# Sparse attention: row sums, squared distances and totals as running sums of ScalarE activations

## The chip, the core and the metric

The kernel runs on one core of a Trainium2 chip. The metric is the device time of one execution in microseconds. The engines are named as the profile names them: PE (TensorE), DVE (VectorE), ACT (ScalarE), POOL (GpSimd), SP (SyncE). Each runs its own queue in order; they meet only at semaphores.

## The reference

Two layers, each an attention and an FFN, with a layer norm behind each of the four parts. The change touches the attention of the second layer: for each row the 32 largest scores are kept, divided by their sum and used to weigh `v`; the result is added to `x` and normalised.

```python
q = einsum('bse,fe->bsf', x, Wq) + bq      # k and v likewise; x is 4 x 1024 x 256
scores = einsum('bqe,bke->bqk', q, k)      # 1024 scores a row
topk_vals, topk_idx = lax.top_k(scores, 32)
sparse_scores = zeros_like(scores).at[b_idx, s_idx, topk_idx].set(topk_vals)
denom = sparse_scores.sum(axis=-1, keepdims=True) + 1e-10
attn = sparse_scores / denom
x = layernorm(x + einsum('bqk,bke->bqe', attn, v))
```

Behind it comes an FFN with blockwise 4-bit quantising of its inputs, weights and hidden values, and the last layer norm.

## The kernel before

Stages run one after the other: constants, linear attention, experts, combine, and last `stage_attention_and_ffn` (L1749), which holds the sparse attention and the second FFN. It works on 32 tiles (`NT`) of 128 rows and 256 columns. The order on each engine is written out by hand, in `slot(t)` and `last_slot()` for the attention and `one(t, ...)` for the FFN; semaphores with counted values join them.

For a tile t of the attention:

- PE computes 128 x 1024 scores (`score`, L2136); ACT copies them to `scores` (`keep_scores`, L2267).
- DVE finds the 32 largest in four rounds: `search` (L1861) finds the next eight and writes them to eight columns of `best32`, `remove` (L1868) sets them to the constant `GONE` in `scores_left`. `best32` has two halves, tile t uses half t % 2. The last removal of a tile increments `taken`.
- ACT's `mark` (L2273) waits for `taken` and turns the removed places into ones and the rest into zeros. POOL's `select` (L2083) multiplies that by the scores.
- PE's `weigh` (L2146) turns the selected scores and multiplies them with `v`; ACT copies in between (`turn`, L2278) and scales the product by 1/total (`weighed_share`, L2286).
- DVE's `total_of` (L1875) has three parts: the sum of the 32 values (L1879), the addition of 1e-10 (L1882), the reciprocal (L1887), written to `share1`.
- POOL's `residual` (L2066) adds `x`. DVE's `moments` (L1889) takes mean and variance of the row with `bn_stats` (L1892) and `bn_aggr` (L1897). POOL's `spread_attended` (L2072) makes the scale and the shift of them, in four small instructions; ACT's `normalise_attended` (L2293) applies them and increments `attended`.

The engines work on different tiles in a slot. In DVE's `slot(t)` (L2009) the rounds 0 and 1 of tile t alternate with the rounds 2 and 3 of tile t - 1, so the last instruction but one of the slot is the last removal of tile t - 1 (the addition of 1e-10 follows it). ACT's `slot(t)` (from L2313) does `mark(t-2)`, `keep_scores(t+1)`, `turn(t-2)`, `normalise_attended(t-3)`, `weighed_share(t-2)`, and in twelve slots the copy of an FFN weight. POOL's loop (L2116) does `residual(t-3)`, `select(t-2)`, `spread_attended(t-3)`. PE (L2251) does `score(t+2)`, `weigh(t-2)` and in twelve slots `turn_weight`. `last_slot` joins the attention to the FFN, whose first tiles are quantised there (`round_x`, L1913, `size_x`, L2358, `keep_x`, L2347); `weigh(31)` and the last two normalisations lie in the first rounds of the FFN.

Of the kernel before, what the change touches and what calls it, by code (L numbers as in the profile page):

```python
# [13 lines left out]
P = 128  # L14
# [17 lines left out]
TOPK = 32  # L32
# [1716 lines left out]
def stage_attention_and_ffn(nc, g):  # L1749
# [10 lines left out]
    with ExitStack() as ctx:  # L1760
# [26 lines left out]
        weighed, pre3 = sb("weighed", [P, DM]), sb("pre3", [P, DM])  # L1787
        stats3, mv3 = sb("stats3", [P, 6]), sb("mv3", [P, 2])
        vare3, rstd3, shift3 = sb("vare3", [P, 1]), sb("rstd3", [P, 1]), sb("shift3", [P, 1])
        minus_one, eps = sb("minus_one", [P, 1]), sb("eps3", [P, 1])  # L1790

# [26 lines left out]
        summed, shared, added = sem("summed3"), sem("shared3"), sem("added3")  # L1818
        stats_done, mv_done = sem("stats_done3"), sem("mv_done3")
        ln3_step, shift3_done, attended = sem("ln_step3"), sem("shift_done3"), sem("attended")  # L1820
# [24 lines left out]
        with nc.Block() as block:  # L1845
# [8 lines left out]
            def _(dve):  # L1854
# [6 lines left out]
                def search(t, r):  # L1861
                    if r == 0:
                        dve.wait_ge(scores_in, t + 1)
                    else:
                        dve.wait_ge(removed[t % 2], t // 2 * (ROUNDS - 1) + r)
                    nc.vector.max(eight(t, r), now(t, r)).then_inc(found[t % 2], 1)  # L1866
# [7 lines left out]

                def total_of(t, part):  # L1875
                    mine = total[:, t % 2:t % 2 + 1]
                    if part == 0:
                        dve.wait_ge(found[t % 2], t // 2 * ROUNDS + ROUNDS)
                        nc.vector.tensor_reduce(mine, best[:, t % 2, :], AX.X, ALU.add).then_inc(summed, 1)  # L1879
                    elif part == 1:  # L1880
                        dve.wait_ge(summed, t * 2 + 1)
                        nc.vector.tensor_scalar(mine, mine, 1e-10, None, ALU.add).then_inc(summed, 1)  # L1882
                    elif part == 2:
                        dve.wait_ge(summed, t * 2 + 2)
                        if t >= 2:
                            dve.wait_ge(out_free, t - 1)
                        nc.vector.reciprocal(share[:, t % 2:t % 2 + 1], mine).then_inc(shared, 1)  # L1887

                def moments(t, part):  # L1889
                    if part == 0:  # L1890
                        dve.wait_ge(added, t + 1)
                        nc.vector.bn_stats(stats3[:, :], pre3[:, :]).then_inc(stats_done, 1)  # L1892
                    elif part == 1:
                        dve.wait_ge(stats_done, t + 1)
                        if t:
                            dve.wait_ge(shift3_done, t)
                        nc.vector.bn_aggr(mv3[:, :], stats3[:, :]).then_inc(mv_done, 1)  # L1897

# [90 lines left out]
                def one(t, s, back, ahead):  # L1989

                    if back(5):
                        centre(t - 5, 1 - s)
                    for part in range(4):
                        if back(4):
                            finish(t - 4, s, part)
                        if ahead == 2:
                            round_x(t + 2, part)
                    silu_gate(t)
                    times_up(t)
                    if t in (0, 2):  # L2000

                        moments(NT - 2 + t // 2, 0)
                        moments(NT - 2 + t // 2, 1)
                    for part in range(4):
                        scale_h(t, s, part)
                        if part < 3 and ahead == 2:
                            round_x(t + 2, 4 + part)

                def slot(t):  # L2009
                    for r in range(2):  # L2010
                        search(t, r)
                        if r == 0 and t >= 2:
                            total_of(t - 2, 2)
                        if t >= 1:
                            search(t - 1, r + 2)
# [12 lines left out]
                def last_slot():  # L2028

                    last = NT - 1  # L2030
                    search(last, 2)
                    total_of(last - 1, 2)
                    dve.wait_ge(scored, NT)
# [3 lines left out]
                    remove(last, 2)  # L2037
                    moments(last - 2, 0)
                    round_x(0, 2)
                    round_x(0, 3)  # L2040
                    search(last, 3)
                    moments(last - 2, 1)
                    round_x(0, 4)
                    total_of(last, 0)
                    remove(last, 3)
                    round_x(0, 5)
                    round_x(0, 6)
                    total_of(last, 1)
                    for part in range(7):
                        round_x(1, part)  # L2050
                        if part == 0:
                            total_of(last, 2)

# [11 lines left out]
            def _(pool):  # L2065
                def residual(t):  # L2066
# [3 lines left out]
                                            ALU.add).then_inc(added, 1)  # L2070

                def spread_attended(t):  # L2072
                    pool.wait_ge(mv_done, t + 1)
                    pool.wait_ge(attended, t)
                    nc.gpsimd.tensor_tensor(vare3[:, :], mv3[:, 1:2], eps[:, :], ALU.add).then_inc(ln3_step, 1)
                    nc.gpsimd.tensor_tensor(shift3[:, :], mv3[:, 0:1], minus_one[:, :], ALU.mult).then_inc(ln3_step, 1)
# [4 lines left out]
                    nc.gpsimd.tensor_tensor(shift3[:, :], shift3[:, :], rstd3[:, :], ALU.mult).then_inc(shift3_done, 1)  # L2081

# [31 lines left out]
                nc.gpsimd.memset(eps[:, :], LN_EPS).then_inc(bias_set, 1)  # L2114
                pool.wait_ge(bias_set, 2)
# [6 lines left out]
                select(NT - 1)  # L2122
                residual(NT - 2)
                spread_attended(NT - 2)
                for t in range(NT):
                    one(t)
                    if t == 0:
                        residual(NT - 1)
                    if t == 2:
                        spread_attended(NT - 1)  # L2130
                for t in range(NT - 4, NT):
# [134 lines left out]
            def _(act):  # L2266
# [19 lines left out]
                def weighed_share(t):  # L2286
# [4 lines left out]
                                         scale=share[:, t % 2:t % 2 + 1]).then_inc(out_free, 1)  # L2291

                def normalise_attended(t):  # L2293
                    act.wait_ge(shift3_done, t + 1)
# [71 lines left out]
                def one(t, s, back, ahead):  # L2366
# [10 lines left out]
                    if t == 0:  # L2377
                        turn(NT - 1)
                        normalise_attended(NT - 2)
                    if back(2):  # L2380
                        keep(t - 2, s)
                    size_h(t, s)
                    if t == 0:
                        weighed_share(NT - 1)
                    if t == 3:
                        normalise_attended(NT - 1)

                act.wait_ge(bias_set, 2)
                keep_scores(0)
# [118 lines left out]
```

## Time and profile before

| what | us |
|---|---|
| median of 3 runs (1979.27 to 1980.67) | 1979.98 |
| the profiled execution | 1981.18 |
| its span, first to last instruction | 1979.3 |
| busy PE / DVE / ACT / POOL | 1768.4 / 1376.0 / 806.6 / 1114.3 |
| attention stage, first to last search | about 1361 to 1677 |

The page gives the span in parts: busy time by engine, the span in 40 slices, the DMA queues, the chain that ended last, and the costliest groups of instructions. The timeline gives single instructions with their start and duration, and in brackets how long the engine had been idle before one and what released it. An average over the whole span says little here, as the stages have different limits; the stage of the change has to be read by itself.

### The profile page before, as it was taken

The page shows a single profiled execution, that of the slowest core. Times are in us where ns is not written, and L with a number is a line of the kernel's source. Part 1 is how long each engine was busy: PE and PEld are TensorE (multiplying, and loading weights), DVE is VectorE, ACT ScalarE, POOL GpSimd, SP SyncE. Part 2 cuts the span into 40 slices and gives each one's busy share as a digit, 9 for nine tenths or more (in the row PEclk, how much of TensorE's full clock was granted, in tenths as well). Part 3 has the DMA queues.
Part 4 walks back from the last instruction along what each step waited for, and adds up shares of the span by engine and source line. Part 5 has one row for each costly group of instructions (what it writes and reads, how often), then busy time and mean ns, then how long its engine had stood idle before and what let it go on. Part 6 is the DMA issues. An engine that isn't in the chain of part 4 may idle for free. (4 is left out here: it accounts for less than half of the span.)

```text
span 1979.3 us, 31836 instructions
## 1 busy us (share of the span) xinstructions
PE 1768.4 (89%) x11034; PEld 1484.9 (75%) x11034; DVE 1376.0 (70%) x2968; ACT 806.6 (41%) x1340; POOL 1114.3 (56%) x824
## 2 busy tenths in 40 slices
PE   5999999999369999999999998588888886999997
PEld 4778777787369999999999998475555554666665
DVE  4676676766446666666666532676999999788885
ACT  4332332322046656666666411232444444344342
POOL 2444434553457877877787500760444444788886
PEclk9999999999679999999999999798999998999999
DMA  2001000110176566566656694320000000000000
GB/s 91 12 23 44 33 28 27 43 33 33 69 235 210 191 204 211 190 202 201 201 194 206 227 356 155 96 77 0 1 1 1 0 1 0 1 11 22 11 22 22
DMA packets 57593, 182.37 MB, mean 92 GB/s; under 512 B 6550, under 2 KB 35478, under 8 KB 42134
## 3 DMA queue, kind: packets, MB, share of 16 engines
q1 hardware_dynamic: 41622, 155.02, 23.3%
q0 software_dynamic: 6144, 16.79, 2.7%
q10 hardware_dynamic: 9728, 9.31, 1.3%
q8 instruction: 54, 0.88, 0.2%
q14 instruction: 45, 0.37, 0.1%
HBM read 157.89 MB, written 23.20 MB: 91 GB/s over the span
## 5 line engine op out<-in xcount | busy, mean ns | idle before, releaser
L1529 POOL TENSOR_TENSOR up_lo<-up_raw,up_hi 128x1024 fp32r<-128x1024 f32 x124 | 296.8, 2406 | 47.2 <-ACT up_hi L1303 46.0
L1536 POOL TENSOR_TENSOR down_lo<-down_raw,down_hi 128x2048 fp32r<-128x2048 f32 x31 | 143.6, 4633 | 100.2 <-ACT down_hi L1321 100.2
L1443 DVE SCALAR_TENSOR_TENSOR silu<-tanh,gate_ps 128x512 f32<-128x512 f32 x124 | 85.2, 687 | 159.6 <-ACT tanh L1352 159.6
L1213 PE MATMUL up_ps<-x_hi,up_hi 128*128 128x256 f32 x496 | 147.9, 298 | 9.1 <-DVE h_lo L1396 7.7
L1303 ACT CAST up_hi<-up_raw 128x1024 fp32r<-128x1024 f32 x124 | 131.1, 1058 | 41.2 <-DMA up_raw<-in_gupT 41.2
L1213 PE MATMUL gate_ps<-x_hi,up_hi 128*128 128x256 f32 x496 | 141.2, 285 | 6.8 <-issue 6.8
L1231 PE MATMUL y_ps<-down_hi,h_hi 128*128 128x256 f32 x496 | 143.4, 289 | 0.0
L1215 PE MATMUL up_ps<-x_lo,up_hi 128*128 128x256 f32 x496 | 141.3, 285 | 0.0
L1216 PE MATMUL up_ps<-x_hi,up_lo 128*128 128x256 f32 x496 | 141.3, 285 | 0.0
L1215 PE MATMUL gate_ps<-x_lo,up_hi 128*128 128x256 f32 x496 | 141.1, 284 | 0.0
L1216 PE MATMUL gate_ps<-x_hi,up_lo 128*128 128x256 f32 x496 | 140.8, 284 | 0.0
L1235 PE MATMUL y_ps<-down_hi,h_lo 128*128 128x256 f32 x496 | 140.8, 284 | 0.0
L1233 PE MATMUL y_ps<-down_lo,h_hi 128*128 128x256 f32 x496 | 140.7, 284 | 0.0
L2162 PE MATMUL out_ps<-v,keptT 128*128 128x256 f32 x512 | 124.1, 397 | 16.5 <-ACT keptT L2283 16.5
L2162 PEld LDWEIGHTS out_ps<-v,keptT 128*128 128x128 f32 x512 | 98.9, 198 | 36.7 <-issue 23.5
L1352 ACT ACTIVATE tanh<-gate_ps 128x512 f32<-128x512 f32 x124 | 74.2, 599 | 114.2 <-PE gate_ps L1216 114.2
L1872 DVE MATCH_REPLACE8 scores_left<-best,scores_left 128x1024 f32<-128x1024 f32 x96 | 116.1, 1210 | 0.0
L2141 PE MATMUL score_ps<-k,q 128*128 128x512 f32 x256 | 114.8, 594 | 1.1 <-PEq L1586 1.1
L1866 DVE MAX8 best<-scores_left 128x8 f32<-128x1024 f32 x96 | 113.6, 1210 | 0.0
L1448 DVE SCALAR_TENSOR_TENSOR up_ps<-silu,up_ps 128x512 f32<-128x512 f32 x124 | 86.3, 696 | 38.1 <-PE up_ps L1216 35.1
L1213 PEld LDWEIGHTS up_ps<-x_hi,up_hi 128*128 128x128 f32 x496 | 95.7, 193 | 20.7 <-DVE h_lo L1396 18.9
L1213 PEld LDWEIGHTS gate_ps<-x_hi,up_hi 128*128 128x128 f32 x496 | 96.0, 194 | 7.2 <-issue 7.2
(371 smaller groups left out, 5266.5 us busy)
## 6 DMA issues: line engine op xcount, KB each, us to landing
up_raw<-in_gupT SPq DMA_DIRECT2D x68, 1024.0 KB, 5.5
down_raw<-in_downT SPq DMA_DIRECT2D x34, 1024.0 KB, 5.0
xs<-dispatch SPq DMA_DIRECT2D x31, 256.0 KB, 2.7
expert_out<-y_out ACTq DMA_DIRECT2D x31, 256.0 KB, 4.8
up_one<-in_gupT SPq DMA_DIRECT2D x6, 1024.0 KB, 6.7
up_two<-in_gupT SPq DMA_DIRECT2D x6, 1024.0 KB, 7.5
xT<-in_xT SPq DMA_DIRECT2D x8, 512.0 KB, 3.6
xin<-in_x SPq DMA_DIRECT2D x8, 512.0 KB, 3.7
```

Source lines behind the costliest of these rows:

```text
L1213: nc.tensor.matmul(out, up_hi[:, m, cols], x_hi[:, d, :], start=(d == 0), stop=False)
L1215: nc.tensor.matmul(out, up_hi[:, m, cols], x_lo[:, d, :], start=False, stop=False)
L1216: mm = nc.tensor.matmul(out, up_lo[:, m, cols], x_hi[:, d, :], start=False, stop=(d == KD - 1))
L1231: nc.tensor.matmul(out, h_hi[:, m, cols], down_hi[:, m, :], start=(m == 0), stop=False)
L1233: nc.tensor.matmul(out, h_hi[:, m, cols], down_lo[:, m, :], start=False, stop=False)
L1235: mm = nc.tensor.matmul(out, h_lo[:, m, cols], down_hi[:, m, :], start=False, stop=(m == NMF - 1))
L1303: nc.scalar.copy(up_hi[:, n * G:(n + 1) * G, :], up_raw[:, n * G * PIECE:(n + 1) * G * PIECE].rearrange("p (m n) -> p m n", m=G)).then_inc ...
L1529: nc.gpsimd.tensor_tensor(up_lo[:, tiles, :], up_raw[:, n * G * PIECE:(n + 1) * G * PIECE].rearrange("p (m n) -> p m n", m=G), up_hi[:, ti ...
L1536: nc.gpsimd.tensor_tensor(down_lo[:, :, :], down_raw[:, :].rearrange("p (m n) -> p m n", m=NMF), down_hi[:, :, :].bitcast(F32), ALU.subtra ...
L1872: nc.vector.match_replace(out=left[:, t % 3, :], in_to_replace=eight(t, r), in_values=now(t, r), imm_value=GONE).then_inc(taken if r == RO ...
L2141: mm = nc.tensor.matmul(score_ps[t % 2][:, half * 512:(half + 1) * 512], g.q[:, d, t, :], g.k[:, d, t % B, half * 512:(half + 1) * 512], s ...
L2162: mm = nc.tensor.matmul(out_ps[:, 0:DM], keptT[:, n, :], g.v[:, n * B + t % B, :], start=(n == 0), stop=(n == NC - 1))
```

## The change

`total_of` on DVE is split up: the sum of the 32 values becomes an ACT activation with a running sum (Identity with `accum_out`), the addition of 1e-10 goes to POOL (`bound`), the reciprocal stays on DVE (`share_of`), behind the search of round 1. `moments` on DVE is gone: ACT sums the row (`add_up`), POOL makes minus the mean of it (`centre_attended`), ACT sums the squared distances (`add_squares`, Square with the mean as its bias), and POOL scales, adds the epsilon, takes the power and multiplies. DVE's first search of a tile gets a wait for the total of the tile that used the same half of `best32`.

```diff
 def search(t, r):                                  # DVE
     if r == 0:
         dve.wait_ge(scores_in, t + 1)
+        if t >= 2:
+            dve.wait_ge(summed, t * 2 - 3)
...
-def total_of(t, part): ...                         # DVE, three parts
-def moments(t, part): ...                          # DVE, bn_stats and bn_aggr
+def share_of(t):                                   # DVE
+    dve.wait_ge(summed, t * 2 + 2)
+    if t >= 2:
+        dve.wait_ge(out_free, t - 1)
+    nc.vector.reciprocal(share[:, t % 2:t % 2 + 1], total[:, t % 2:t % 2 + 1]).then_inc(shared, 1)
...
 def slot(t):                                       # DVE
     for r in range(2):
         search(t, r)
-        if r == 0 and t >= 2:
-            total_of(t - 2, 2)
         if t >= 1:
             search(t - 1, r + 2)
-        if r == 1 and t >= 3:
-            moments(t - 3, 1)
+        if r == 1 and t >= 2:
+            share_of(t - 2)
         remove(t, r)
         if t >= 1:
-            if r == 1:
-                total_of(t - 1, 0)
             remove(t - 1, r + 2)
-            if r == 1:
-                total_of(t - 1, 1)
-        if r == 0 and t >= 3:
-            moments(t - 3, 0)
...
+def centre_attended(t):                            # POOL
+    pool.wait_ge(rows_summed, t + 1)
+    pool.wait_ge(attended, t)
+    nc.gpsimd.tensor_tensor(off_mean[:, :], row_sum[:, :], minus_part[:, :], ALU.mult).then_inc(centred, 1)
...
 def spread_attended(t):                            # POOL
-    pool.wait_ge(mv_done, t + 1)
...
+    pool.wait_ge(squared, t + 1)
+    pool.wait_ge(centred, t + 1)
+    nc.gpsimd.tensor_tensor(vare3[:, :], square_sum[:, :], part_of[:, :], ALU.mult).then_inc(ln3_step, 1)
+    pool.wait_ge(ln3_step, t * 3 + 1)
+    nc.gpsimd.tensor_tensor(vare3[:, :], vare3[:, :], eps[:, :], ALU.add).then_inc(ln3_step, 1)
...
+def bound(t):                                      # POOL
+    pool.wait_ge(summed, t * 2 + 1)
+    mine = total[:, t % 2:t % 2 + 1]
+    nc.gpsimd.tensor_tensor(mine, mine, small[:, :], ALU.add).then_inc(summed, 1)
...
 for t in range(2, NT + 1):                         # POOL
     if t >= 3:
         residual(t - 3)
     select(t - 2)
+    bound(t - 2)
     if t >= 3:
+        centre_attended(t - 3)
         spread_attended(t - 3)
...
+def total_of(t):                                   # ACT
+    act.wait_ge(found[t % 2], t // 2 * ROUNDS + ROUNDS)
+    act.wait_ge(summed, t * 2)
+    if t >= 2:
+        act.wait_ge(shared, t - 1)
+    nc.scalar.activation(best_copy[:, :], best[:, t % 2, :], ACT.Identity,
+                         accum_out=total[:, t % 2:t % 2 + 1]).then_inc(summed, 1)
+
+def add_up(t):                                     # ACT
+    act.wait_ge(added, t + 1)
...
+    nc.scalar.activation(squares3[:, :], pre3[:, :], ACT.Identity,
+                         accum_out=row_sum[:, :]).then_inc(rows_summed, 1)
+
+def add_squares(t):                                # ACT
+    act.wait_ge(centred, t + 1)
...
+    nc.scalar.activation(squares3[:, :], pre3[:, :], ACT.Square, bias=off_mean[:, :],
+                         accum_out=square_sum[:, :]).then_inc(squared, 1)
...
 def slot(t):                                       # ACT
     if t >= 2:
         mark(t - 2)
+        total_of(t - 2)
+    if t >= 3:
+        add_up(t - 3)
     if t + 1 < NT:
         keep_scores(t + 1)
     if t >= 2:
         turn(t - 2)
     if t >= 3:
+        add_squares(t - 3)
         normalise_attended(t - 3)
     if t >= 2:
         weighed_share(t - 2)
...
 def last_slot():                                   # ACT
     act.wait_ge(scored, NT)
     mark(NT - 2)
+    total_of(NT - 2)
+    add_up(NT - 3)
     size_x(0)
     turn(NT - 2)
     mark(NT - 1)
+    total_of(NT - 1)
+    add_squares(NT - 3)
     normalise_attended(NT - 3)
     size_x(1)
     weighed_share(NT - 2)
     keep_x(0, 0)
+    add_up(NT - 2)
```

`last_slot` on DVE loses `moments` and keeps `share_of(30)` behind the search of round 3 and `share_of(31)` behind both roundings; the FFN's rounds 0 and 2 lose `moments` on DVE and get `add_squares(30)`, `add_up(31)` and, in round 3, `add_squares(31)` on ACT. POOL sets three more constants at the start.

## Rows read from the trace of the kernel before

**Rows 1.** The page, part 4: the chain that ended last, by engine and line.
```profile
DVE scores_left L1872 6%; DVE best L1866 6%; PE y_ps L2231 4%; PE gate_ps L2208 4%; PE up_ps L2208 4%; PE turnh_ps L2219 1%; PE out_ps L2162 1%; PE turnh_ps L2196 0%; POOL scores_left L2086 0%; DVE share L1887 0%; DVE total L1882 0%; PE score_ps L2141 0%; DVE stats L1892 0%; DVE total L1879 0%; PE turn_ps L2155 0%
```

**Rows 2.** Table by stretches: length, busy us of PE, PEld, DVE, ACT, POOL; PE clock; DMA.
```profile
1632.42:1642.31 9.89, 8.46 (x34) 5.46 (x33) 9.89 (x20) 4.10 (x6) 4.21 (x7) 1.00 0.00 0
...
1652.20:1662.09 9.89, 5.86 (x24) 4.76 (x24) 9.89 (x20) 3.74 (x5) 4.08 (x6) 0.83 0.00 1
```

**Rows 3.** Timeline of DVE (start, duration, instruction, idle before): first search of six slots.
```profile
1361.28 1.23 DVE L1866 MAX8 best<-scores 128x8 f32<-128x1024 f32 x1 [10.78 <-ACT scores L2271]
...
1366.33 1.22 DVE L1866 MAX8 best<-scores 128x8 f32<-128x1024 f32 x1
...
1375.76 1.22 DVE L1866 MAX8 best<-scores 128x8 f32<-128x1024 f32 x1
...
1385.25 1.22 DVE L1866 MAX8 best<-scores 128x8 f32<-128x1024 f32 x1
...
1642.31 1.22 DVE L1866 MAX8 best<-scores 128x8 f32<-128x1024 f32 x1
...
1652.19 1.22 DVE L1866 MAX8 best<-scores 128x8 f32<-128x1024 f32 x1
```

**Rows 4.** Timeline of DVE, within a slot.
```profile
1641.12 1.21 DVE L1872 MATCH_REPLACE8 scores_left<-best,scores_left 128x1024 f32<-128x1024 f32 x1
1642.24 0.15 DVE L1882 TENSOR_SCALAR total<-total 128x1 f32<-128x1 f32 x1
...
1650.84 0.18 DVE L1879 TENSOR_REDUCE total<-best 128x1 f32<-128x32 f32 x1
1650.94 0.08 DVE L1872 MATCH_VALUE_LOAD scores_left<-best,scores_left 128x8 f32 x1
```

**Rows 5.** Timeline of ACT: the first scores, one slot, and a mark followed directly.
```profile
1360.23 1.01 ACT L2271 COPY scores<-score_ps 128x1024 f32<-128x1024 f32 x1 [4.08 <-PE score_ps L2141]
...
1641.72 0.45 ACT L2290 ACTIVATE weighed<-out_ps,share 128x256 f32<-128x256 f32 x1
1642.37 1.15 ACT L2275 ACTIVATE scores_left<-scores_left,minus_one 128x1024 f32<-128x1024 f32 x1 [0.19 <-DVE scores_left L1872]
1646.04 1.01 ACT L2271 COPY scores<-score_ps 128x1024 f32<-128x1024 f32 x1 [2.52 <-POOL scores_left L2086]
...
1679.20 1.15 ACT L2275 ACTIVATE scores_left<-scores_left,minus_one 128x1024 f32<-128x1024 f32 x1
1680.25 0.59 ACT L2295 ACTIVATE rows<-pre,shift,rstd 128x256 f32<-128x256 f32 x1
```

**Rows 6.** Timeline of POOL: first and last step of the chain from moments to shift.
```profile
1649.84 0.19 POOL L2075 TENSOR_TENSOR vare<-mv,eps 128x1 f32<-128x1 f32 x1 [3.89 <-DVE mv L1897]
...
1650.88 0.19 POOL L2081 TENSOR_TENSOR shift<-shift,rstd 128x1 f32<-128x1 f32 x1
```

**Rows 7.** Timeline of PE: the product with v, with and without scores around it.
```profile
1647.68 3.69 PE L2162 MATMUL out_ps<-v,keptT 128*128 128x256 f32 x16 [0.58 <-ACT keptT L2283]
...
1657.56 4.90 PE L2162 MATMUL out_ps<-v,keptT 128*128 128x256 f32 x16 [0.35 <-ACT keptT L2283]
```

**Rows 8.** Groups of ACT instructions, shapes apart (busy us, mean ns, idle before).
```profile
L702 ACT ACTIVATE expl<-shifted 128x32 f32<-128x32 f32 x8 | 1.8, 229 | 21.3 <-DVE shifted L848 21.3
...
L200 ACT ACT_TABLE_LOAD x1 | 1.3, 1283 | 0.8 <-PEq L2500 0.8
...
L210 ACT ACTIVATE k_decay<-lng,left 128x8 f32<-128x8 f32 x1 | 0.3, 286 | 0.0
```

**Rows 9.** Timelines of DVE and PE at the hand-over to the FFN.
```profile
1670.78 1.21 DVE L1872 MATCH_REPLACE8 scores_left<-best,scores_left 128x1024 f32<-128x1024 f32 x1
...
1677.87 1.21 DVE L1872 MATCH_REPLACE8 scores_left<-best,scores_left 128x1024 f32<-128x1024 f32 x1
...
1684.05 2.63 PE L2208 MATMUL gate_ps<-gateT,xqT 128*128 128x352 f32 x8 [0.61 <-ACT xqT L2351]
...
1706.54 0.42 DVE L1892 BATCH_NORM_STATS2 stats<-pre 128x6 f32<-128x256 f32 x1
```

More of the change, by code:

```diff
@@ L1787, in stage_attention_and_ffn @@
         weighed, pre3 = sb("weighed", [P, DM]), sb("pre3", [P, DM])
-        stats3, mv3 = sb("stats3", [P, 6]), sb("mv3", [P, 2])
+        squares3, row_sum, off_mean, square_sum = sb("squares3", [P, DM]), sb("row_sum", [P, 1]), sb("off_mean", [P, 1]), sb("square_sum", [P, 1])
+        best_copy = sb("best_copy", [P, TOPK])
         vare3, rstd3, shift3 = sb("vare3", [P, 1]), sb("rstd3", [P, 1]), sb("shift3", [P, 1])
-        minus_one, eps = sb("minus_one", [P, 1]), sb("eps3", [P, 1])
+        minus_one, eps, small = sb("minus_one", [P, 1]), sb("eps3", [P, 1]), sb("small3", [P, 1])
+        minus_part, part_of = sb("minus_part", [P, 1]), sb("part_of", [P, 1])
         with ExitStack() as banks:
@@ L1818, in stage_attention_and_ffn @@
         summed, shared, added = sem("summed3"), sem("shared3"), sem("added3")
-        stats_done, mv_done = sem("stats_done3"), sem("mv_done3")
+        rows_summed, centred, squared = sem("rows_summed"), sem("centred3"), sem("squared3")
         ln3_step, shift3_done, attended = sem("ln_step3"), sem("shift_done3"), sem("attended")
@@ L1873, in remove @@
                                             imm_value=GONE).then_inc(taken if r == ROUNDS - 1 else removed[t % 2], 1)
[L1875 to L1897, printed above, removed]
+                def share_of(t):
[3 more added lines that the diff above has]
+                    nc.vector.reciprocal(share[:, t % 2:t % 2 + 1], total[:, t % 2:t % 2 + 1]).then_inc(shared, 1)
                 def scaled(part, src, a, scale, over, cols):
@@ L1999, in one @@
                     times_up(t)
-                    if t in (0, 2):
-                        moments(NT - 2 + t // 2, 0)
-                        moments(NT - 2 + t // 2, 1)
                     for part in range(4):
@@ L2031, in last_slot @@
                     search(last, 2)
-                    total_of(last - 1, 2)
                     dve.wait_ge(scored, NT)
@@ L2037, in last_slot @@
                     remove(last, 2)
-                    moments(last - 2, 0)
                     round_x(0, 2)
@@ L2041, in last_slot @@
                     search(last, 3)
-                    moments(last - 2, 1)
+                    share_of(last - 1)
                     round_x(0, 4)
-                    total_of(last, 0)
                     remove(last, 3)
-                    round_x(0, 5)
-                    round_x(0, 6)
-                    total_of(last, 1)
+                    for part in (5, 6):
+                        round_x(0, part)
                     for part in range(7):
                         round_x(1, part)
-                        if part == 0:
-                            total_of(last, 2)
+                    share_of(last)
                 for t in range(NT):
@@ L2070, in residual @@
                                             ALU.add).then_inc(added, 1)
+                def centre_attended(t):
+                    pool.wait_ge(rows_summed, t + 1)
+                    pool.wait_ge(attended, t)
+                    nc.gpsimd.tensor_tensor(off_mean[:, :], row_sum[:, :], minus_part[:, :], ALU.mult).then_inc(centred, 1)
                 def spread_attended(t):
-                    pool.wait_ge(mv_done, t + 1)
-                    pool.wait_ge(attended, t)
-                    nc.gpsimd.tensor_tensor(vare3[:, :], mv3[:, 1:2], eps[:, :], ALU.add).then_inc(ln3_step, 1)
-                    nc.gpsimd.tensor_tensor(shift3[:, :], mv3[:, 0:1], minus_one[:, :], ALU.mult).then_inc(ln3_step, 1)
+                    pool.wait_ge(squared, t + 1)
[3 more added lines that the diff above has]
+                    nc.gpsimd.tensor_tensor(vare3[:, :], vare3[:, :], eps[:, :], ALU.add).then_inc(ln3_step, 1)
                     pool.wait_ge(ln3_step, t * 3 + 2)
@@ L2080, in spread_attended @@
                     pool.wait_ge(ln3_step, t * 3 + 3)
-                    nc.gpsimd.tensor_tensor(shift3[:, :], shift3[:, :], rstd3[:, :], ALU.mult).then_inc(shift3_done, 1)
+                    nc.gpsimd.tensor_tensor(shift3[:, :], off_mean[:, :], rstd3[:, :], ALU.mult).then_inc(shift3_done, 1)
+                def bound(t):
+                    pool.wait_ge(summed, t * 2 + 1)
+                    mine = total[:, t % 2:t % 2 + 1]
+                    nc.gpsimd.tensor_tensor(mine, mine, small[:, :], ALU.add).then_inc(summed, 1)
                 def select(t):
@@ L2114, in _ @@
                 nc.gpsimd.memset(eps[:, :], LN_EPS).then_inc(bias_set, 1)
-                pool.wait_ge(bias_set, 2)
+                nc.gpsimd.memset(small[:, :], 1e-10).then_inc(bias_set, 1)
+                nc.gpsimd.memset(minus_part[:, :], -1.0 / DM).then_inc(bias_set, 1)
+                nc.gpsimd.memset(part_of[:, :], 1.0 / DM).then_inc(bias_set, 1)
+                pool.wait_ge(bias_set, 5)
                 for t in range(2, NT + 1):
@@ L2119, in _ @@
                     select(t - 2)
+                    bound(t - 2)
                     if t >= 3:
+                        centre_attended(t - 3)
                         spread_attended(t - 3)
                 select(NT - 1)
+                bound(NT - 1)
                 residual(NT - 2)
+                centre_attended(NT - 2)
                 spread_attended(NT - 2)
@@ L2129, in _ @@
                     if t == 2:
+                        centre_attended(NT - 1)
                         spread_attended(NT - 1)
@@ L2291, in weighed_share @@
                                          scale=share[:, t % 2:t % 2 + 1]).then_inc(out_free, 1)
+                def total_of(t):
[7 more added lines that the diff above has]
+                    act.wait_ge(added, t + 1)
+                    if t:
+                        act.wait_ge(centred, t)
+                        act.wait_ge(squared, t)
+                    nc.scalar.activation(squares3[:, :], pre3[:, :], ACT.Identity,
+                                         accum_out=row_sum[:, :]).then_inc(rows_summed, 1)
+                def add_squares(t):
+                    act.wait_ge(centred, t + 1)
+                    act.wait_ge(rows_summed, t + 1)
+                    if t:
+                        act.wait_ge(ln3_step, t * 3)
+                    nc.scalar.activation(squares3[:, :], pre3[:, :], ACT.Square, bias=off_mean[:, :],
+                                         accum_out=square_sum[:, :]).then_inc(squared, 1)
                 def normalise_attended(t):
@@ L2378, in one @@
                         turn(NT - 1)
+                        add_squares(NT - 2)
                         normalise_attended(NT - 2)
@@ L2384, in one @@
                         weighed_share(NT - 1)
+                    if t == 2:
+                        add_up(NT - 1)
                     if t == 3:
+                        add_squares(NT - 1)
                         normalise_attended(NT - 1)
-                act.wait_ge(bias_set, 2)
+                act.wait_ge(bias_set, 5)
                 keep_scores(0)
```

## The prediction

> **What bounds the kernel now.** I read the page first. Its chain of work that ended last spends its DVE share on two lines, the removals of L1872 and the searches of L1866 [rows 1]. Both belong to the sparse attention, so only that stretch has to be costed closely. The table by stretches then shows, for one slot of that stage, 9.89 us of DVE work in 9.89 us, with ACT busy for 4.10 and POOL for 4.21 [rows 2]. DVE is the bound there, and what is removed from its queue is worth its full issue time.
>
> The DVE timeline gives the slot. I mark slots by the search that reads `scores`, the first instruction of each. From 1642.31 to 1652.19 it is 9.88 us. Slot 1 takes 1375.76 - 1366.33 = 9.43 us, slot 2 takes 1385.25 - 1375.76 = 9.49 us [rows 3]. Slot 1 holds only the eight big instructions, the reduction and the 1e-10 addition; slot 2 adds the reciprocal; from slot 3 on the two moments are there too. One instruction starts before the one ahead has ended, so I count from start to start and not by durations.
>
> **What is removed from DVE.** Slot 3 and later against slot 2: 9.88 - 9.49, and with the rounding 0.39 to 0.40 us, is what `bn_stats` and `bn_aggr` cost. The addition takes 0.07 us (1642.24 to 1642.31) and the reduction 0.10 us (1650.84 to 1650.94) [rows 3, 4]. That is 0.57 us in each of the 29 slots from 3 to 31, and 0.17 us in slots 1 and 2: 16.5 + 0.3 = 16.8 us. The reciprocal stays and only moves within its slot. Alone this would make a slot of 9.32 us.
>
> **What is added to DVE: one wait.** The first search of tile t (from t = 2) now waits for `summed` >= 2t - 3, and that value exists only once ACT's `total_of(t - 2)` is done, because both use the same half of `best32`. In ACT's queue `total_of(t - 2)` stands behind `mark(t - 2)`, and `mark(t - 2)` waits for `taken`, the last removal of tile t - 2. That removal is the last instruction of DVE's slot t - 1, and the waiting search is the next one on DVE. So in every slot from 2 to 31, 30 in all, DVE stands still from the end of its last removal until ACT has seen it, marked 1024 columns and summed 32. Behind the waiting search the whole queue of DVE is held, since it runs in order.
>
> The terms, from the removal's end at 1641.12 + 1.21 = 1642.33:
> - until mark starts: 0.04 us (1642.37, and the view names DVE as its releaser) [rows 4, 5];
> - mark until the next ACT instruction can start: 1.05 us, from 1679.20 to 1680.25, where another activation follows a mark directly [rows 5];
> - the sum of 32 columns with its accumulator, A: not in this trace. The nearest row without an accumulator is an activation of 128x32 at 0.229 us [rows 8]; this is the low end, since at least one whole activation is there. If the accumulator has to be read out by an instruction of its own, two short ones in sequence cost at most 2 x 0.286 = 0.57 us by the dearest short row [rows 8]; this is the high end. I take the middle, 0.40 us;
> - ACT's end to the search's start: 1360.23 + 1.01 = 1361.24 to 1361.28, 0.04 us [rows 3, 5];
> - the overlap that DVE loses: next to a removal the following instruction starts before its end. 1641.12 to 1642.24 is 1.12 us, the duration 1.21: 0.09 us [rows 4].
>
> Together 0.04 + 1.05 + 0.40 + 0.04 + 0.09 = 1.62 us for each slot, with 1.45 and 1.79 us at the ends of A. Times 30: 48.6 us (43.5 to 53.7). The new slot is 9.32 + 1.62 = 10.94 us.
>
> **ACT's other additions.** In a slot, `add_up` follows `total_of` about 1.5 us after the removal's end, and takes about 0.6 us (0.45 us for 256 columns without an accumulator [rows 5], the rest an allowance for it). Behind it `keep_scores` waits for POOL's selection anyway: ACT is idle for 2.52 us there now [rows 5]. `add_squares` follows the second `keptT` copy, about 5.7 us after the removal's end, and takes about 0.7 us with its accumulator; POOL's chain behind it goes from 1649.84 to 1651.07, 1.23 us now [rows 6], and about 1.4 us with one more dependent step; `normalise_attended` then ends near 8.5 us. `weighed_share` behind it needs PE's product, which ends at 1647.68 + 3.69 = 1651.37, 9.04 us after 1642.33 [rows 7]. So this cover is there with some 0.5 us to spare. ACT is through with `weighed_share` (0.45 us) at 9.6 us, and with the weight copies of twelve slots at about 10.4 us, ahead of the next removal's end at 10.94 us. Without the stall, in a slot of 9.32 us, that cover would be gone and ACT would be the late one; that matters for the experiments, not for this sum. I price both at nothing.
>
> **POOL's additions.** The three more memsets at the start lie before the first scores. `bound` and `centre_attended` stand behind the selection, in the gap of 3.89 us in which POOL now waits for DVE's `mv` [rows 6]. `share_of(t - 2)` on DVE needs `bound(t - 2)` at about 4 us and asks for it at about 8.4 us. Price: nothing.
>
> **The hand-over to the FFN.** In `last_slot` nothing waits for `summed` before a search, and DVE loses 0.5 us of small work. Now the first FFN product starts at 1684.05, 12.1 us after the last removal of tile 30 (1670.78 + 1.21 = 1671.99) [rows 9]. In the new order the last removal of tile 31 ends 7.1 us after tile 30's now (1677.87 + 1.21 = 1679.08) [rows 9], and 6.6 without the small work. Behind it stand `mark(31)`, `total_of(31)`, `add_squares(29)`, POOL's chain, `normalise_attended(29)` `size_x(1)` and `weighed_share(30)`, and then the copy that releases the product: about 6.6 + 1.05 + 0.4 + 0.6 + 1.4 + 0.6 + 0.3 + 0.4 + 0.4 = 11.75 us, most of them estimates from durations. That is a gain of 0.4 us, with 0 and 1 us as its ends. In the FFN the statistics at t = 0 lie beside a wait for PE; those at t = 2 (1706.54, 0.42 us) lie beside no idle time of DVE, which is late there [rows 9], a gain of 0.4 us. `add_squares(31)` and its chain hold POOL and ACT up by about 1.1 us at t = 3; PE is late there, not they. Sum: -0.8 us.
>
> **Sum.** 48.6 - 16.8 - 0.8 = +31.0 us. The profiled execution took 1981.18 us around a span of 1979.3; it would take 2012.2. It stands 1.2 us above the median of the runs, 1979.98, so the median becomes 2011.0. With A at its ends: 2005.9 and 2016.1.
>
> **A rule against the change.** An activation of 32 columns takes 0.229 us on ACT [rows 8], DVE's reduction of 32 columns 0.18 us [rows 4]. The Trainium skill (ScalarE: Activation LUTs, Rules for kernel authors) says additions belong on VectorE, and has about 0.3 us plus 0.83 ns per element for an activation with a pointer bias. By that price 32 columns are an estimated 0.33 us, and the sum would be 2 us below mine. By durations alone the rule speaks against the move but decides nothing, as ACT has the idle time; the order of the waits decides.
>
> **Rivals.**
> 1. The wait costs nothing or little, and the kernel is faster. Its place is the first search of each slot; it decides at a stall of 17.6 / 30 = 0.59 us. Below that the change gains, at zero 1979.98 - 17.6 = 1962.4 us. For it: DVE's small work is really removed. Against it: mark alone takes 1.05 us after the removal, by its rows [rows 5], so more than 0.59 us passes before the sum can even start. It can only hold if I read the order of the two queues wrongly. 0.04.
> 2. A longer slot gives PE more idle time and a lower clock. In a slot without scores the granted clock was 0.83 instead of 1.00 [rows 2], and the product took 4.90 us instead of 3.69, 1.33 times as long [rows 7]. The 8.46 us of PE work in a slot [rows 2] would become 11.2, and with the 0.6 us that PE waits for the first `keptT` copy PE would be the bound at 11.8 us: 0.8 us a slot above mine, 30 times, some 2035 us. Against it: the slot with the low clock held 5.86 us of PE work in 9.89, or 59%; the new one would hold 8.46 in 10.94, or 77%. 0.06.
> 3. The accumulator costs more than any short row, or Square needs a table of its own. Loads of a table take 1.283 us and are rows of their own; the first is at a line of the constants, and none is in the attention stage [rows 8]. With A at 1 us: 18 us more, 2029 us. 0.06.
> 4. My forecast, 0.84.
>
> **How the numbers follow.** The range joins the ends of A, 2005.9 and 2016.1, with 4 us below and 6 above for the hand-over (1 us), 0.03 us of reading error in each slot's stall and saving (2 us together), and the nearer parts of rivals 2 and 3: 2002 to 2022. About 0.2% (4 us) is what a measurement of this kernel can tell from no change. Faster by over that: 0.04 (rival 1); within it: 0.01; slower: 0.95.
>
> **What would show it.** In the changed kernel the DVE timeline should have eight big instructions and one reciprocal in a slot, then a gap of about 1.6 us before the search that reads `scores`, released by ACT's sum, 30 times and some 46 us in all (the lost overlap is no part of the gap); slots of 10.9 us; mark 0.04 us after the last removal; ACT idle before `keep_scores` and before the weighed share. If the gap is there but of another size, A is wrong. If the gap is missing, the forecast is wrong from its root. If mark starts later than the removal's end, rival 2 or a late ACT has come in.

## The result and the profile after

The changed kernel took 2014.76 us (median of 4 runs, 2012.44 to 2015.6) beside 1979.62 us for the kernel before: 1.0174 times as long, with a 95% interval of 1.0162 to 1.0186. The forecast was 2011.0 us with a range of 2002 to 2022. The span of the profiled execution went from 1979.3 to 2012.6 us.

The page gives DVE less work than before (1376.0 us then) and ACT more (806.6 then):

```profile
PE 1780.6 (88%) x11034; PEld 1493.7 (74%) x11034; DVE 1362.4 (68%) x2840; ACT 847.1 (42%) x1532; POOL 1125.3 (56%) x891
```

DVE's timeline of one slot, against [rows 3, 4] (start, duration, instruction, idle time before it and its releaser):

```profile
1648.39 1.21 DVE L1876 MATCH_REPLACE8 scores_left<-best,scores_left 128x1024 f32<-128x1024 f32 x1
1651.10 1.23 DVE L1870 MAX8 best<-scores 128x8 f32<-128x1024 f32 x1 [1.50 <-ACT best_copy L2286]
...
1658.01 0.14 DVE L1883 RECIPROCAL share<-total 128x1 f32<-128x1 f32 x1
...
1662.03 1.23 DVE L1870 MAX8 best<-scores 128x8 f32<-128x1024 f32 x1 [1.50 <-ACT best_copy L2286]
```

The slot is 1662.03 - 1651.10 = 10.93 us; it was 9.88, and 10.94 was forecast. The small work is gone but for the reciprocal, and the search that reads `scores` now has idle time before it. The releaser is ACT's sum. ACT's timeline shows what that sum stood behind:

```profile
1649.63 1.15 ACT L2263 ACTIVATE scores_left<-scores_left,minus_one 128x1024 f32<-128x1024 f32 x1 [1.42 <-DVE scores_left L1876]
1650.69 0.21 ACT L2286 ACTIVATE best_copy<-best 128x32 f32<-128x32 f32 x1
1650.81 0.19 ACT L2286 ACTIVATION_READ_ACCUMULATOR best_copy<-best 128x1 f32 x1
1650.90 0.40 ACT L2294 ACTIVATE squares<-pre 128x256 f32<-128x256 f32 x1
```

The removal ends at 1649.60, mark starts at 1649.63, the sum at 1650.69; its accumulator is read out by 1651.00, and the search starts at 1651.10. ACT itself had waited 1.42 us for the removal: the engine is free, it is only asked at the last moment. The waits of the stage, summed (us in total, times, longest):

```profile
DVE best L1870 <- ACT best_copy L2286: 46.5, 30, 2.0
```

**The ledger.** From the first search of slot 1 to that of slot 31 the stage took 329.50 us (1365.47 to 1694.97) and 1662.08 - 1366.33 = 295.75 before: +33.75. From there to the first FFN product it took 21.44 against 21.97: -0.53. From that product to the end of the span 296.19 against 295.25: +0.94. The stages ahead of slot 1 ended 0.86 earlier, which the change does not touch. The four make +33.3, the difference of the spans.

### The profile page after: what moved, and what is told of

Same layout as the page of the kernel before. It is cut to its first block and busy times, and to the rows that moved or that the text cites. A ratio compares the mean times of both kernels' runs of the same rounds, so it can differ in the third digit from the quotient of the medians.

```text
span 2012.6 us, 32093 instructions
## 1 busy us (share of the span) xinstructions
PE 1780.6 (88%) x11034; PEld 1493.7 (74%) x11034; DVE 1362.4 (68%) x2840; ACT 847.1 (42%) x1532; POOL 1125.3 (56%) x891
## 5 line engine op out<-in xcount | busy, mean ns | idle before, releaser
L2150 PE MATMUL out_ps<-v,keptT 128*128 128x256 f32 x512 | 135.0, 423 | 15.4 <-ACT keptT L2271 15.4
L2150 PEld LDWEIGHTS out_ps<-v,keptT 128*128 128x128 f32 x512 | 106.7, 214 | 39.1 <-issue 22.7
L2066 POOL TENSOR_TENSOR scores_left<-scores_left,scores 128x1024 f32<-128x1024 f32 x32 | 75.2, 2349 | 61.6 <-ACT scores_left L2263 61.6
```

Source lines behind the costliest of these rows:

```text
L2150: mm = nc.tensor.matmul(out_ps[:, 0:DM], keptT[:, n, :], g.v[:, n * B + t % B, :], start=(n == 0), stop=(n == NC - 1))
```

## Experiments

The theory: the cost is the order removal, mark, sum, search, in which each step waits for the one before on another engine, and nothing else. The main rival: the moved work itself, by ACT's load, by contention or by a lower clock of PE. Two kernels split the change, one took only the wait, one took the wait away by memory, and three changed only the order on ACT. The last three runs follow up what was left over: PE's waits in the FFN, and ACT's loop from one mark to the next.

**The wait alone.** The kernel before, nothing moved:

```diff
     if r == 0:
         dve.wait_ge(scores_in, t + 1)
+        if t >= 2:
+            dve.wait_ge(marked, t - 1)
```

> The kernel before with one wait more: from tile 2 on, DVE's first search of tile t waits until ACT has marked tile t-2. No work is moved. Theory (the order removal, mark, sum, search is the cost): a gap of 0.03 + 1.15 + 0.10 = 1.28 us before 30 searches, each slot 1.28 + 0.09 - 0.07 = 1.30 us longer (the addition of 1e-10 hides in the gap), 39 us in all, about 2019 us. Rival (the moved work on ACT and POOL, or a lower clock that comes with it, is the cost): nothing is moved, so about 1980 us.

Measured: 2018.95 us, 1.0199 times the kernel before (1.0182 to 1.0216). Its slots are 11.20 us (1599.20 to 1610.40), and 11.24 to 11.64 us with a weight copy:

```profile
1599.20 1.23 DVE L1868 MAX8 best<-scores 128x8 f32<-128x1024 f32 x1 [1.22 <-ACT scores_left L2277]
...
1610.40 1.23 DVE L1868 MAX8 best<-scores 128x8 f32<-128x1024 f32 x1 [1.22 <-ACT scores_left L2277]
```

One wait costs 39 us, with no work moved. The rival's 1980 us is out. The table by stretches gives 14 of the 29 slots from slot 2 on a granted clock of 0.85 or below, against 3 in the kernel before. So the lower clock too comes with the longer slots, and needs none of the moved work.

**The totals alone.** In the changed kernel `bn_stats` and `bn_aggr` are back on DVE, `add_up`, `centre_attended` and `add_squares` are gone; `total_of` on ACT, `bound` on POOL and the wait stay.

> Only the totals are moved to ACT and POOL, with the wait that goes with them; the moments stay on DVE as in the kernel before. Theory: 30 x 1.59 us of stall less 31 x 0.17 us of small work, +42 us, about 2022 us, slower than the whole change. Rival (moved work): a part of the moved work, so less than the whole change costs, below 2010 us.

Measured: 2024.84 us, 1.0225 (1.0208 to 1.0242), so slower than the whole change although less is moved. Most slots are 11.32 us, with the same gap of 1.50 us; 9.34 + 0.40 + 1.59 = 11.33. In the twelve slots with a weight copy ACT's mark came later too. There the gap was 1.63 to 1.71 us in eleven, and 2.97 us in one, in which PE's product took 6.74 us. All gaps together are 48.1 us, 3.1 more than thirty of 1.50: that is the size of what the time lies above the expected 2022 us.

**The moments alone.** The other half: totals on DVE, moments on ACT and POOL, no new wait.

```diff
     if r == 0:
         dve.wait_ge(scores_in, t + 1)
-        if t >= 2:
-            dve.wait_ge(summed, t * 2 - 3)
```

(and `total_of` in its three parts on DVE as in the kernel before, without `total_of` on ACT and `bound` on POOL)

> Only the moments are moved to ACT and POOL; the totals stay on DVE, and DVE's search has no new wait. Theory: DVE's slot falls to 9.49 us where ACT keeps up; ACT's own loop from mark to the next mark is 9.00 us to PE's product and 0.42 us behind it, and longer by 0.3 to 0.5 us in the twelve slots with a weight copy. 17 slots gain 0.40 us, 12 gain about 0; the FFN gives back about 1 us: about 1973 us, no gap on DVE before the search. Rival (moved work): two of the three activations are there with their accumulators, so slower than 1980 us.

Measured: 1974.96 us, 0.9975 (0.9963 to 0.9988). Slots are 9.49 to 9.50 us throughout:

```profile
1583.78 1.23 DVE L1868 MAX8 best<-scores 128x8 f32<-128x1024 f32 x1
...
1593.27 1.23 DVE L1868 MAX8 best<-scores 128x8 f32<-128x1024 f32 x1
```

So in the stage two of the three moved sums, with their accumulators, gain what they take off DVE, also in the slots with a weight copy, where I had expected nothing. There ACT's marks are 9.76 to 9.85 us apart: ACT falls behind, but DVE's slots stay at 9.49 us. Up to slot 31 the stage gains 11.0 us (284.77 against 295.75 from the first search of slot 1), and the kernel only 4.6. From slot 31 to the first FFN product it took 25.96 against 21.97 us, and from there to the end 297.50 against 295.25.

**The wait taken away by memory.** All moved work stays; `best32` has three parts:

```diff
-        best = sb("best32", [P, 2, TOPK])
+        best = sb("best32", [P, 3, TOPK])
...
-                        if t >= 2:
-                            dve.wait_ge(summed, t * 2 - 3)
+                        if t >= 3:
+                            dve.wait_ge(summed, t * 2 - 5)
```

> The changed kernel with best32 in three parts instead of two, so that DVE's first search of tile t waits for the total of tile t-3. All moved work stays where the change put it. Theory: the stall is gone, DVE's small work is gone, the bound becomes ACT's loop through PE's product, 9.42 us, and about 9.85 us with a weight copy: 17 x 0.47 + 12 x 0.05 = 8.6 us below the kernel before, less 1 us in the FFN, about 1972 us. Rival (moved work or clock): stays near 2014 us.

Measured: 1974.90 us, 0.9977 (0.9967 to 0.9987). Slots are 9.34 us at first, 9.75 to 9.83 from slot 11 to 18 (weight copies), and 9.40 or 9.41 behind them. ACT's timeline shows the new bound, the loop from mark to mark with PE's product in it:

```profile
1589.06 1.14 ACT L2263 ACTIVATE scores_left<-scores_left,minus_one 128x1024 f32<-128x1024 f32 x1
...
1598.10 0.47 ACT L2278 ACTIVATE weighed<-out_ps,share 128x256 f32<-128x256 f32 x1 [0.82 <-PE out_ps L2150]
1598.47 1.14 ACT L2263 ACTIVATE scores_left<-scores_left,minus_one 128x1024 f32<-128x1024 f32 x1
```

The mark has no idle time before it: it starts as soon as `weighed_share` allows, 9.41 us after the last one. The stage gained 11.0 us up to slot 31 (289.79 against 300.80 us from the first search), and the kernel only 4.7. From the start of slot 31 to the first FFN product it took 25.88 us, and 21.97 before. Once PE has no scores left its granted clock is lower (0.81 from 1661.03 to 1677.57), its product takes 4.98 us, and the loop is 10.4 us for the last tiles, however fast DVE is. The FFN took 297.53 us, 2.3 more than before; the runs with the loop cut show where that lies.

```profile
1659.95 1.42 PE L2143 MATMUL turn_ps<-ident,scores_left 128*128 128x128 f32 x8 [4.02 <-POOL scores_left L2066]
1661.38 4.98 PE L2150 MATMUL out_ps<-v,keptT 128*128 128x256 f32 x16
1670.38 1.61 PE L2143 MATMUL turn_ps<-ident,scores_left 128*128 128x128 f32 x8 [4.02 <-POOL scores_left L2066]
```

**One more sum behind mark.** Only the order on ACT:

```diff
                         mark(t - 2)
-                        total_of(t - 2)
                     if t >= 3:
                         add_up(t - 3)
+                    if t >= 2:
+                        total_of(t - 2)
```

> The changed kernel with add_up ahead of total_of on ACT, so that one more activation with its accumulator stands between mark and the sum for which DVE waits. No work is added. Theory: the gap before DVE's first search grows from 1.50 by the 0.40 us that add_up holds ACT, to 1.90 us, in the 29 slots from 3 on: +11.6 us on 2014.8, about 2026 us. If the wait were not what ends last in a slot, the order of two ACT instructions would change nothing: about 2015 us.

Measured: 2025.53 us, 1.0230 (1.0213 to 1.0247), with slots of 11.33 us:

```profile
1567.41 1.23 DVE L1870 MAX8 best<-scores 128x8 f32<-128x1024 f32 x1 [1.90 <-ACT best_copy L2286]
...
1578.74 1.23 DVE L1870 MAX8 best<-scores 128x8 f32<-128x1024 f32 x1 [1.89 <-ACT best_copy L2286]
```

What stands between mark and the sum passes into every slot in full.

**The sum ahead of mark.**

```diff
-                        mark(t - 2)
                         total_of(t - 2)
+                        mark(t - 2)
```

> The changed kernel with total_of ahead of mark on ACT. The sum no longer stands behind the last removal, but it now stands inside the loop from mark through PE's product to the next mark. Theory: the loop is 9.00 + 0.04 + 0.38 + 0.21 = 9.63 us, and about 9.98 us with a weight copy; DVE's gap shrinks to about 0.3 us: 17 x 0.26 - 12 x 0.09 = 3.3 us below the kernel before in the stage, of which the end of the stage gives back some: 1977 to 1981 us. If ACT's load and not the order of its queue were the cause, it would stay near 2015 us.

Measured: 1982.42 us, 1.0009 (0.9999 to 1.0018). Two instructions exchanged on ACT are worth 32 us. The slots are as expected, 9.61 to 9.70 us and 9.96 to 10.04 with a weight copy. Slots 2 and 30 took 11.33 and 11.40 us, at the run-in and the end of the loop; I had allowed too little for that, and the time is 1 us above the expected stretch.

**The sum a slot earlier.** `best32` keeps two parts, the wait stays:

```diff
                         mark(t - 2)
-                        total_of(t - 2)
...
                         normalise_attended(t - 3)
+                    if t >= 1:
+                        total_of(t - 1)
                     if t >= 2:
                         weighed_share(t - 2)
```

(`last_slot` on ACT loses its `total_of(30)`, which now lies in slot 31)

> The changed kernel with total_of(t-1) ahead of weighed_share(t-2) in ACT's slot t, where ACT waits for PE's product. best32 keeps its two parts and DVE keeps its wait. Theory: the sum is ready before the search asks for it, so there is no gap; the bound is the loop from mark to mark, 9.42 us and 9.77 us with a weight copy, as with three parts of best32: about 1975 us. Rival (the wait itself, or the moved work, costs): near 2015 us.

Measured: 1975.62 us, 0.9975 (0.9965 to 0.9986); slots 9.41 us, and 9.77 with a weight copy. From the trace: DVE still stood 0.33 us in those, since ACT was late as a whole. The wait costs nothing where the sum is early; it is the same result as with three parts.

**The last tile's steps a round later** in the FFN:

```diff
                     if t == 2:                          # POOL
                         centre_attended(NT - 1)
+                    if t == 3:
                         spread_attended(NT - 1)
...
                         add_squares(NT - 1)             # ACT, at t == 3
+                    if t == 4:
                         normalise_attended(NT - 1)
```

> The changed kernel with the last tile's steps in the FFN one round later: POOL's spread_attended(31) behind its round 3, ACT's normalise_attended(31) at the end of round 4. Theory: PE's waits for the xqT copy in rounds 3 and 4, 0.20 and 1.04 us, come from ACT and POOL being held up by add_squares(31) and the chain behind it, and go: from the first gate product to the end of the span 1.2 us less (596.19 - 1.2). Rival: they come from another place and stay. By its time alone this run can't tell the two apart; the trace does.

Measured: 2014.29 us in a single run, which by itself says nothing. (The 596.19 of the expectation stands for the 296.19 us of the ledger.) PE's timeline in the changed kernel has two waits there that the kernel before has not:

```profile
1741.42 0.44 PE L2184 MATMUL turnh_ps<-ident,xq 128*128 128x128 f32 x2 [0.67 <-DVE xq L1920]
...
1744.43 0.85 PE L2207 MATMUL turnh_ps<-ident,hq 128*128 128x128 f32 x6 [0.20 <-ACT xqT L2372]
...
1754.26 0.84 PE L2207 MATMUL turnh_ps<-ident,hq 128*128 128x128 f32 x6 [1.04 <-ACT xqT L2372]
```

With the steps a round later only the wait of 0.20 us is left, and from the first gate product to the end it took 2012.5 - 1717.12 = 295.38 us, 0.81 us less:

```profile
1745.14 0.85 PE L2208 MATMUL turnh_ps<-ident,hq 128*128 128x128 f32 x6 [0.20 <-ACT xqT L2373]
```

So the 1.04 us came from the chain of the last tile. The 0.20 us did not; `add_up(31)` ahead of that round's tanh is left as its likely cause, and that was not tried.

**The loop cut.** The sums stay where the change moved them; the order on ACT and POOL is another:

```diff
 def slot(t):                                       # ACT
     if t >= 2:
         mark(t - 2)
-        total_of(t - 2)
     if t >= 3:
-        add_up(t - 3)
+        weighed_share(t - 3)
+    if FIRST_W <= t - 1 < FIRST_W + NW:
+        keep_weight(t - 1 - FIRST_W)
     if t + 1 < NT:
         keep_scores(t + 1)
     if t >= 2:
         turn(t - 2)
     if t >= 3:
+        add_up(t - 3)
         add_squares(t - 3)
+    if t >= 1:
+        total_of(t - 1)
+    if t >= 3:
         normalise_attended(t - 3)
-    if t >= 2:
-        weighed_share(t - 2)
-    if FIRST_W <= t < FIRST_W + NW:
-        keep_weight(t - FIRST_W)
...
 for t in range(2, NT + 1):                         # POOL
-    if t >= 3:
-        residual(t - 3)
     select(t - 2)
     bound(t - 2)
     if t >= 3:
+        residual(t - 3)
         centre_attended(t - 3)
```

(`last_slot` on ACT likewise begins with `mark(30)`, `weighed_share(29)`, and has `add_up(29)` behind `turn(30)`)

> The moved sums as in the changed kernel, in another order on ACT and POOL: mark(t-2), weighed_share(t-3), the weight copy, keep_scores, turn, add_up(t-3), add_squares(t-3), total_of(t-1), normalise_attended(t-3); POOL selects before it adds the residual. The sum for which DVE waits is a slot early, and mark no longer stands behind PE's product. Theory: DVE's small work was worth its issue time all along and only the order on ACT hid it: slots of 9.34 us in all 30, no gap, mark 0.04 us behind the last removal; 30 x 0.55 = 16.4 us below the kernel before in the stage, at its end nothing given back, 1.2 us more in the FFN: about 1965 us. Rival (PE has become the bound at 8.97 us of work and its waits, or ACT's chain of sums, about 9.2 us long, is late): slots of 9.5 us or more, about 1970 us or above.

Measured: 1964.40 us, 0.9919 (0.9906 to 0.9933), faster than both kernels. All slots from slot 2 on are 9.34 us:

```profile
1570.98 1.24 DVE L1870 MAX8 best<-scores 128x8 f32<-128x1024 f32 x1
...
1580.32 1.24 DVE L1870 MAX8 best<-scores 128x8 f32<-128x1024 f32 x1
```

ACT's mark starts 0.04 us after the last removal (1569.85 + 1.23 = 1571.08), and the weighed share behind it waits for nothing:

```profile
1571.12 1.15 ACT L2262 ACTIVATE scores_left<-scores_left,minus_one 128x1024 f32<-128x1024 f32 x1 [0.30 <-DVE scores_left L1876]
1572.17 0.46 ACT L2277 ACTIVATE weighed<-out_ps,share 128x256 f32<-128x256 f32 x1
```

From slot 31's start to the first FFN product it took 1666.63 - 1645.71 = 20.92 us, so the 3.9 us that three parts of `best32` had given back at the end are gone with the loop. The order of the weighed share, of the sums and of POOL's residual were changed together here; what each is worth alone was not tried.

The stage up to slot 31 gained 15.6 us, 16.4 expected. The FFN took 297.27 us, 2.0 more than before where I had expected 1.2. PE's wait for the `xqT` copy is 1.07 us of that. The rest is in the last rounds: in the last 20.2 us of the span the granted clock is 0.73 (0.87 in the kernel before and in the changed one), and PE's next to last product takes 4.82 us, where it took 3.74 in the changed kernel:

```profile
1949.20 4.82 PE L2218 MATMUL y_ps<-w_downT,hqT 128*128 128x256 f32 x12
```

Why the clock is lower there the runs don't show. It is 0.73 or 0.74 in six other runs too, with e8_totals_only, one of the slowest, among them, so it does not simply go with a shorter stage.

**Both together.**

> As e9_loop_cut, and the last tile's steps in the FFN one round later as in e7_last_tile_later. Theory: 0.8 us less than e9_loop_cut from the first gate product to the end of the span, the 1.04 us wait of PE in round 4 being gone; the medians are too near each other to tell apart.

Measured: 1963.44 us, 0.9918 (0.9904 to 0.9932). The two can't be told apart by time, as expected. From the first gate product to the end it took 1960.2 - 1663.92 = 296.28 us, and 1963.9 - 1666.63 = 297.27 without it: 0.99 us less. The wait of 1.07 us is gone, and that product at the end took 0.22 us longer (5.04 us).

## Why the forecast held, and where it was off

**The stall (forecast 1.62 us a slot, measured 1.59).** The step stands. It is a gap of 1.50 us and 0.09 us of lost overlap. Of its terms, mark's start (0.03 for 0.04) and mark's length (1.06 for 1.05) fitted. A was 0.31 us (1650.69 to 1651.00), where I took the middle of my bounds, 0.40. The way from ACT's end to the search was 0.10 us, where the row from the first scores had given 0.04. The two errors (0.09 too much, 0.06 too little) hide each other for the most part; that the stall came out within 0.03 us is in part luck. The groups of ACT instructions give the parts of A:

```profile
L2286 ACT ACTIVATE best_copy<-best 128x32 f32<-128x32 f32 x32 | 6.9, 214 | 0.0
...
L2286 ACT ACTIVATION_READ_ACCUMULATOR best_copy<-best 128x1 f32 x32 | 6.0, 188 | 0.0
```

The readout is an instruction of its own, and starts 0.12 us after the activation. The Trainium skill (ScalarE: Activation LUTs, What ACT_TABLE_LOAD costs) has 186 ns and 0.833 ns a column where scale and bias are immediates, an estimated 213 ns here; the trace agrees at 214. I had used its figure for a pointer bias.

**The slot without the stall (forecast 9.32 us, measured 9.34).** e9_loop_cut shows it bare. DVE's small work was worth 0.55 us a slot (9.89 to 9.34) rather than 0.57.

**Cover on ACT and POOL.** Priced at nothing; right in most slots, wrong in six. There the gap was 1.64 to 2.02 us in place of 1.50, 1.6 us in all. This was rival 2 in a small part: the table by stretches (length, busy us of PE, PEld, DVE, ACT, POOL; PE clock; DMA) gives a lower granted clock for such a slot, and the product with v took 5.38 us in all six (3.69 in [rows 7]). Behind it came the weighed share, in two of the six a weight copy, and mark was late. In two more slots, at 0.84, the product took 4.89 and 4.80 us and mark was in time. The stretches shown are cut every 10.93 us; the slot itself goes from 1463.93 to 1475.37.

```profile
1463.77:1474.70 10.93, 8.55 (x34) 6.13 (x33) 9.43 (x13) 5.05 (x12) 4.41 (x8) 0.84 0.01 1
1474.70:1485.63 10.93, 9.72 (x40) 6.12 (x39) 9.44 (x13) 5.66 (x14) 4.50 (x8) 1.00 0.00 0
```

```profile
1467.78 5.38 PE L2150 MATMUL out_ps<-v,keptT 128*128 128x256 f32 x16 [0.59 <-ACT keptT L2271]
```

```profile
1475.37 1.23 DVE L1870 MAX8 best<-scores 128x8 f32<-128x1024 f32 x1 [2.00 <-ACT best_copy L2286]
```

As a bound of every slot rival 2 is out: the slots around it had a clock of 1.00 and 10.93 us.

**The hand-over (forecast -0.8 us in all, measured +0.9).** This is the part that missed. Its gain of 0.4 us ahead of the first product did not come: the product started 12.0 us after the last removal of tile 30 (1703.20 + 1.21 = 1704.41 to 1716.41), not 11.75. ACT's steps were in time (mark(31) 6.57 us after that removal, 6.6 forecast), but PE's product took 5.57 us where it had taken 4.63, at a granted clock of 0.72 in that stretch (0.86 in the kernel before), and ACT's weighed share waited 0.43 us for it:

```profile
1704.41:1716.41 12.00, 7.67 (x26) 6.18 (x26) 9.79 (x23) 6.84 (x17) 6.09 (x9) 0.72 0.00 0
```

In the kernel before:

```profile
1678.59 4.63 PE L2162 MATMUL out_ps<-v,keptT 128*128 128x256 f32 x16
```

In the changed kernel:

```profile
1710.02 5.57 PE L2150 MATMUL out_ps<-v,keptT 128*128 128x256 f32 x16
1715.42 0.38 PE L2184 MATMUL turnh_ps<-ident,xq 128*128 128x128 f32 x2
1716.41 2.63 PE L2196 MATMUL gate_ps<-gateT,xqT 128*128 128x352 f32 x8 [0.61 <-ACT xqT L2372]
```

In the FFN the gain of 0.4 us from the removed moments came (1716.41 to 1741.42 is 25.01 us, 25.42 before), but the sentence that POOL's and ACT's delay of 1.1 us at t = 3 lies beside PE's work was wrong: PE waited 1.04 us for the `xqT` copy behind it, shown by e7_last_tile_later.

**Rivals.** Rival 1 (no cost from the wait) fell with e1_wait_only: the wait alone is worth 39 us. Its point of decision, 0.59 us, is passed by mark alone. Rival 3: the accumulator was cheaper than my middle value, and no table load appeared in the attention.

**The sum.** In the profiled executions +33.3 us against +31.0: the stage up to slot 31 gave 33.75 for 32.3, of which 1.6 are the slots with the late mark; slot 31's own body and the hand-over -0.5 for -1.0; the FFN +0.9 for -0.4; and the stages ahead of it, which the change does not touch, ended 0.9 us earlier.

## What to carry to other kernels

Work moved from the engine that sets the pace to an idle one gains its issue time only if its result is ready before the busy engine asks for it; a buffer with two parts turns a late reader into a wait of the writer. Look up what stands ahead of the moved step in the other engine's queue, and what that waits for: here it was the busy engine's own last instruction, so the stall was fixed by the order and not by the size of the sum. With the same instructions in another order the change went from 1.7% slower to 0.8% faster.

## What the runs showed of the hardware

- A running sum on ACT is two instructions, the activation and a readout of 0.188 us (0.206 behind the squares), which starts before the activation has ended. Square took no table load.
- PE's granted clock fell in single slots of the changed kernel, where PE had been idle for 2.1 us before a tile's transposes (1.8 us in the slots with a weight copy, 5.5 us in the first and the last). Ten of the 29 slots from slot 2 on lie at 0.85 or below, the first and the last among them; in e1_wait_only, which moves no work, it is 14. In e9_loop_cut, with slots of 9.34 us and a wait of 0.54 us before the transposes (0.20 with a weight copy), the clock was 1.00 in all but the first and the last of the 29 (0.63 and 0.64). What sets the moment of such a fall the runs don't show.
